# One-hots with the step index innermost, from 16-bit operands, in a graph kernel's count and sort

### Which function is being tuned?

```python
def _L1_gnn_ref(h, edge_index, edge_attr, W, a):      # one of the four
    Wh = (h @ W).reshape(N, HEADS, OUT_F)
    e = einsum("ehd,hd->eh", Wh[src], a_src) + einsum("ehd,hd->eh", Wh[dst], a_dst) + edge_attr @ a_edge.T
    attention = softmax(where(e >= 0, e, ALPHA * e), axis=1)
    h_prime = zeros_like(Wh).at[src].add(attention[:, :, None] * Wh[dst])
    return elu(h_prime.reshape(N, HEADS * OUT_F))

h = maximum(_layernorm(x), 0);  x = x + _L0_gnn_ref(h, edge_index, L0_gnn_Wl, L0_gnn_bl, L0_gnn_Wr, L0_gnn_br)
h = maximum(_layernorm(x), 0);  x = x + _L1_gnn_ref(h, edge_index, edge_attr_16, L1_gnn_W, L1_gnn_a)
h = maximum(_layernorm(x), 0);  x = x + _L2_gnn_ref(h, edge_index, L2_gnn_Ws, L2_gnn_bs)   # 5 rounds of max
h = maximum(_layernorm(x), 0);  x = x + _L3_gnn_ref(h, edge_index, L3_gnn_W, L3_gnn_b)
```

### What was edited?

Both one-hots of a chunk are laid out with the 17 steps innermost instead of outermost. The comparison reads a 16-bit copy of the two id parts and a 16-bit iota that is repeated 17 times; three copies ahead of the count make these. TensorE reads the one-hots of a step with a stride of 17 elements, as weights and as the moving operand, and VectorE reads the small one with a stride in the product after the placing. The third one-hot stays as it was.

```diff
-        lo_hot = [take([K, TILES], F16) for s in range(RING)]
+        lo_hot = [take([TILES, K], F16) for s in range(RING)]
...
+        src_hi_h = take([BLOCK_GROUPS * P], F16)
+        src_lo_h = take([BLOCK_GROUPS * P], F16)
...
+        iota_steps = take([P, K], F16)
...
-                  .rearrange("p (k n) -> p k n", k=K) for s in range(RING)]
+                  .rearrange("p (n k) -> p n k", k=K) for s in range(RING)]
...
-                        last = nc.tensor.matmul(count_ps, hi_hot[s][:, k, :], lo_hot[s][:, k, :],
+                        last = nc.tensor.matmul(count_ps, hi_hot[s][:, :, k], lo_hot[s][:, :, k],
...
-                        last = nc.tensor.matmul(delta_ps[:, :, k + 1], hi_hot[s][:, k, :], lo_hot[s][:, k, :],
+                        last = nc.tensor.matmul(delta_ps[:, :, k + 1], hi_hot[s][:, :, k], lo_hot[s][:, :, k],
...
-                                                        lo_hot[s][:, a + j, :], start=False, stop=True)
+                                                        lo_hot[s][:, :, a + j], start=False, stop=True)
...
+            step(v.tensor_copy(src_hi_h[:, 0:STEPS + K], src_hi[:, 0:STEPS + K]))
+            step(v.tensor_copy(src_lo_h[:, 0:STEPS + K], src_lo))
+            step(v.tensor_copy(iota_steps, iota[:].unsqueeze(2).broadcast_to([P, P, K])))
...
-                return v.tensor_tensor(hot, iota[:, 0:width].unsqueeze(1).broadcast_to([P, K, width]),
-                                       value[:, chunk(n)].unsqueeze(2).broadcast_to([P, K, width]), ALU.is_equal)
+                return v.tensor_tensor(hot, iota_steps[:, 0:width, :],
+                                       value[:, chunk(n)].unsqueeze(1).broadcast_to([P, width, K]), ALU.is_equal)
...
-                    one_hot(hi_hot[s], P, src_hi, n)
-                    one_hot(lo_hot[s], TILES, src_lo, n).then_inc(count_hot_made, 1)
+                    one_hot(hi_hot[s], P, src_hi_h, n)
+                    one_hot(lo_hot[s], TILES, src_lo_h, n).then_inc(count_hot_made, 1)
...
-                    step(v.tensor_tensor(place_products, place_ps, lo_hot[s], ALU.mult))
+                    step(v.tensor_tensor(place_products, place_ps, lo_hot[s].rearrange("p t k -> p k t"), ALU.mult))
```

More of the change, by code:

```diff
@@ L229, in build @@
         hi_rows = [take([K * P], I16) for s in range(RING)]
+        src_hi_h = take([BLOCK_GROUPS * P], F16)
+        src_lo_h = take([BLOCK_GROUPS * P], F16)
+        take = carver(U[:].rearrange("p t d -> p (t d)")[:, 2 * BLOCK_GROUPS * P:])
+        iota_steps = take([P, K], F16)
         take = carver(R[:].rearrange("p t d -> p (t d)"))
@@ L1202, in all_hots @@
             def all_hots(s, n, turn):
-                one_hot(hi_hot[s], P, src_hi, n)
-                one_hot(lo_hot[s], TILES, src_lo, n).then_inc(hot_made, 1)
+                one_hot(hi_hot[s], P, src_hi_h, n)
+                one_hot(lo_hot[s], TILES, src_lo_h, n).then_inc(hot_made, 1)
                 dve.wait_ge(hi_rows_loaded[s], turn * 16)
```

### Where does the old version spend its time?

How to read it: one execution, slowest core, us unless ns; L and a number is a source line. 1 busy time by engine, 2 the same in 40 slices (tenths; PEclk the granted TensorE clock), 3 DMA queues, 4 the chain that set the end, 5 groups by cost and what they waited for, 6 DMA issues and landing times.

```text
span 7219.9 us, 129252 instructions
## 1 busy us (share of the span) xinstructions
PE 5993.4 (83%) x37821; PEld 3716.6 (51%) x37822; DVE 5474.2 (76%) x16478; ACT 1242.8 (17%) x2469; POOL 4718.0 (65%) x4567
## 2 busy tenths in 40 slices
PE   2774458489998499978999699996999879995998
PEld 2662225345554355545555355553555445553776
DVE  9888998889998787766877678776887767776223
ACT  0442444111111111111111111111111110000112
POOL 0887777077777477766777677776777767776000
PEclk9786889789999799998999899998999989997999
DMA  1222226233333233333333333332333333333321
GB/s 55 79 81 65 90 91 197 69 91 116 111 114 114 68 128 127 120 120 97 127 127 122 102 119 127 120 125 92 127 127 125 120 98 126 120 124 116 101 82 55
DMA packets 346618, 779.06 MB, mean 108 GB/s; under 512 B 110778, under 2 KB 236504, under 8 KB 310648
## 3 DMA queue, kind: packets, MB, share of 16 engines
q1 hardware_dynamic: 160824, 491.77, 18.3%
q0 software_dynamic: 145920, 249.73, 13.7%
q10 hardware_dynamic: 39744, 36.19, 1.9%
HBM read 409.09 MB, written 368.25 MB: 108 GB/s over the span
## 4 chain that ended last, share of the span: by engine, by line
POOL 32%; PE 24%; issue 19%; DVE 18%; DMA 5%; DVEq 2%; ACT 0%; POOLq 0%; SPq 0%
POOL edge_rows L643 30%; PE psum L811 12%; PE psum L875 4%; PE psum L869 4%; DMA edge_rows<-table,src_i 4%; DVE edge_rows L1518 3%; DVE hot_area L1468 3%; PE psum L860 2%; DVE hot_area L1412 2%; DVE hot_area L1415 2%; POOL R L643 2%; DVE region L1219 1%; DVE region L1148 1%; DVE edge_rows L1148 1%; DVEq L1407 1%
## 5 line engine op out<-in xcount | busy, mean ns | idle before, releaser
L811 PE MATMUL psum<-region,hot_area 128*128 128x384 bf16 (+1 forms) x27600 | 4557.5, 327 | 180.4 <-DVE hot_area L1468 123.8
L811 PEld LDWEIGHTS psum<-region,hot_area 128*128 128x128 bf16 x27600 | 2672.3, 97 | 2064.6 <-DVE hot_area L1468 189.6
L643 POOL DMA_INDIRECT edge_rows<-table,src_i x2990 | 2975.6, 995 | 1035.5 <-issue 911.8
L1468 DVE TENSOR_SCALAR hot_area<-ids_row,node_id 128x512 bf16<-128x512 int16 x6900 | 2331.9, 362 | 203.3 <-PE psum L811 195.4
L1518 DVE SCALAR_TENSOR_TENSOR edge_rows<-edge_rows,key 128x128 f32<-128x128 f32 x3680 | 1260.8, 343 | 544.3 <-DMA edge_rows<-table,src_i 538.8
L647 POOL DMA_INDIRECT payload_sorted<-sorted_sb,dst_i x782 | 869.2, 1112 | 405.4 <-issue 238.1
L643 POOL DMA_INDIRECT edge_rows<-wide_table,dst_i x598 | 685.9, 1147 | 182.2 <-issue 182.2
L1053 ACT ACTIVATE region<-psum 128x384 f32<-128x384 f32 (+1 forms) x1104 | 454.3, 498 | 2026.5 <-PE psum L811 2024.6
L1427 DVE TENSOR_TENSOR region<-region,psum 128x512 f32<-128x512 f32 (+1 forms) x336 | 206.0, 629 | 377.8 <-PE psum L869 375.7
L849 PE MATMUL psum<-hot_area 128*128 128x400 bf16 x992 | 238.4, 395 | 228.8 <-DVE hot_area L1415 228.8
L1053 ACT ACT_TABLE_LOAD x110 | 141.1, 1283 | 1505.8 <-PE psum L811 1504.6
(11 more groups left out here) (286 smaller groups left out, 3712.1 us busy)
## 6 DMA issues: line engine op xcount, KB each, us to landing
running_d<-edge_rows SPq DMA_DIRECT2D x230, 1088.0 KB
hot_area<-pair_counts SPq DMA_DIRECT2D x34, 1600.0 KB
running_s<-edge_rows SPq DMA_DIRECT2D x46, 1088.0 KB
edge_rows<-table,src_i POOLq DMA_INDIRECT x2990
pair_counts<-hot_area SPq DMA_DIRECT2D x200, 200.0 KB
ids_row<-fetched_ids_d ACTq DMA_DIRECT2D x230, 128.0 KB, 3.0
R<-pair_counts SPq DMA_DIRECT2D x16, 1600.0 KB
H<-hi_rows SPq DMA_DIRECT2D x47, 544.0 KB
```

The lines of the kernel that those rows point to most:

```text
L643: pool.indirect_dma_start(out=out_, out_offset=None, in_=table_, in_offset=bass.IndirectOffsetOnAxis(ap=index, axis=0)).then_inc(done, 16)
L811: last = nc.tensor.matmul(fetched_ps[s][j][:, 0:PARTS * width], node_hot[g][:, b, j * P:(j + 1) * P], parts[:, t, :, 0:width], start=t == ...
L1468: made = v.tensor_scalar(node_hot[g][:, b, 0:KP[s] * P], ids_row[s][:], node_id[:, t:t + 1], None, ALU.is_equal)
```

### How long did it take before?

| | us |
|---|---|
| median of three executions | 7228.18 |
| profiled execution | 7221.67 |
| its span in the trace | 7219.9 |
| busy in the span: TensorE / VectorE / GpSimd / ScalarE | 5993.4 / 5474.2 / 4718.0 / 1242.8 |
| one-hots at L1148, 17 x 128, 93 of them | 225.2 |
| one-hots at L1148, 17 x 25, 93 of them | 55.5 |
| scatters of the edges run | from 169.5 to 1275.8 |

### What happened to the run time?

The kernel needs nearly the same time, 0.34% less.

The kernel after takes 7201.94 us in the median (7190.93 to 7212.79), against 7225.95 us before in the same comparison: 24.0 us less, a ratio of 0.9966 with a 95% interval of 0.9957 to 0.9976. One of the ten executions of the kernel before took 23950.0 us, which nothing here explains; without it the median is 7225.75 us. The forecast was 7154 us, with a range of 7132 to 7195 us. The profiled execution has a span of 7194.3 us, against 7219.9 us.

A forecast was written before the change was run, and what follows sets the result against it. VectorE's one-hots were taken to bound the count, with TensorE's placing nearly level in the sort. From 7228 us, minus 66 (count), minus 12 (sort), plus 4 (setup copies) gave 7154 us, range 7132 to 7195 us.

The forecast's parts named there:

- its mechanism: In the one-hot comparisons on VectorE: 16-bit operands with unit step halve the bytes and so, by estimate, the time per element.
- The count: In the count, where VectorE sets the pace: one-hots shortened to 1.21 and about 0.37 us save 1.44 us a chunk, 66 us.
- the setup copies: Ahead of the count: making the 16-bit copies adds about 4 us.
- The sort: In the sort: one-hots shrink by 1.44 us, but only about 0.25 us a chunk is gained, 12 us over 46 chunks.
- the placing as the last to end: In the sort's chunk: TensorE has nearly caught up, so after about 0.25 us saved the placing ends last.
- strided reads seem cheap: On TensorE: placing matmuls with a strided moving operand take 216 ns against 198 ns contiguous, so strided reads cost little.
- Its 0.25 us a chunk: In the sort: the time free before the placing ends last, from placing end 308.35, third hot 308.83, product start 308.75 us.
- The rival of strided weights: Weight loads stop overlapping, 17 matmuls 3.13 us instead of 0.63: count +0.23, sort perhaps +1.5 us a chunk, about 7310; slower 0.05.
- milder penalty: A smaller cost of strided weight loads than the full loss of overlap would leave the time near 7200 to 7230 us.

### Why was the prediction wrong?

The main cause of the outcome: the change gains 55.5 us in the count (56.6 in the trace), as its mechanism promised, and the sort gives more than half of it back, since there the small one-hot is read with a stride on the path that ends the chunk. A chunk of the sort went from 8.83 to 9.70 us, 39.5 us over the sort in the traces; by the times the loss is 31.5 us (55.5 - 24.0). With the sort put back alone the kernel took 7168.05 us, against 7223.58 before; with only the small one-hot put back in the sort it took 7169.07 us; with the small one-hot new and the large one old it took 7200.3 us, the same as the whole change (7201.94 us).

- **The count: right, a little too large.** The forecast was 66 us from one-hots of 1.21 and 0.37 us, less 4 us for the setup copies. They took 1.35 and 0.39 us, and the count's pace fell from 2.84 to 1.57 us a chunk, 58 us over 46 chunks; the three copies took 2.5 us (0.58, 0.58 and 1.29). The sort's first scan came 56.6 us earlier, where the forecast had 62. The count reads both one-hots with a stride as well, and pays nothing for it: TensorE's burst grew from 0.63 to 1.25 us and still fits under VectorE's 1.57. The Trainium skill, "VectorE: DVE Perf Modes", "What auto-detection actually checks", lets a two-source operation handle two elements at a time when all tensors are 16-bit with unit step. The trace agrees: 2176 elements went from 2.42 to 1.35 us, though the rows of 17 have an odd length.
- **The sort: wrong, and in sign.** The forecast was 0.25 us less a chunk, 12 us, measured 0.88 us more, 39.5 us. That shorter one-hots would leave the placing as the last to end was right: VectorE's wait for it grew from 3.4 to 86.4 us. What failed is the step "strided reads seem cheap", by which the sum had no term for the strided reads of the small one-hot. They cost 33.7 us: the sort took 436.7 us from first to last scan, and 403.0 us with that one-hot alone put back, 9.70 and 8.96 us a chunk. The gain of 12 us showed in no run either. Its 0.25 us a chunk was not worked out from the rows given with it: from the end of the last placing matmul to the product's start they have 0.40 us.
- **The row behind that step.** It compared mean durations, 216 ns for matmuls whose moving operand was strided and 198 ns for contiguous ones. Those matmuls overlap, so a mean hides what a matmul adds; the distance from start to start shows it. It also was another stride: 18 elements of 16 bits there, 17 in the change. With the change a step of three placing matmuls went from 0.12 to about 0.145 us, some 0.4 us over the 17 steps of a chunk. With the placing alone given a contiguous one-hot, the trace's chunk fell to 9.35 us and the time to 7189.52 us.
- **A reader that the forecast left out.** VectorE's product after the placing also reads the small one-hot with a stride. It grew from 0.59 to 0.93 us, in the stretch between the placing and the next table, for which the next placing waits. With the product alone given a contiguous one-hot, the trace's chunk fell to 9.42 us, but the time, 7197.89 us, is no further below its own before (23.8 us) than after the whole change (24.0). So the product's own growth is shown, and its share in the chunk by one trace only.
- **The rival of strided weights: real, but small here.** The forecast's way to a slower kernel had 17 matmuls at 3.13 us. They took 1.2 us instead of 0.59 at full clock. With only the large one-hot new in the sort, a chunk took 8.96 us, against 8.87 with none of the change there: the 1.07 us that VectorE saves came back as its waits for TensorE, most likely for these matmuls. The forecast's milder penalty, at 7200 to 7230 us, is where the time came out, but it was named without a mechanism of its own, and the loss lies in the small one-hot's reads.
- **The clock fell too, but is not the origin.** In the sort the granted clock fell from 0.81 to 0.64 on average, so more of a chunk ran at 1.2 GHz instead of 2.4. Short one-hots are not what brings the slow sort: with the comparison slow again (2.43 us) and all strides kept, it ran at 9.72 us a chunk and a clock of 0.67. Nor is the clock most of the loss: among chunks with a granted clock from 0.60 to 0.75 the pace was 8.85 us before (17 chunks) and 9.74 us after (13), 0.89 us more at like clock. After the change the pace was 9.90 us where the clock was under 0.6 (22 chunks), 9.07 from 0.75 to 0.9 (6) and 9.45 above (4). What the lower clock adds was not separated further, nor why it is granted for less of the time.

### What carries over to other kernels?

A layout that suits the writer must be priced at every reader, stage by stage: the same strided one-hots were free in the count, where TensorE had waited 104.3 us for VectorE in 46 chunks, and cost more than they gave in the sort, where two of their readers stand at the end of the chunk. Price a stride by the distance from start to start in a burst, not by the mean duration of overlapping matmuls, and at the stride that the change will have. Where a helper serves two stages, try the change in one of them alone; here the count alone gained 55.5 us and the whole change 24.0 us, each against its own runs of the kernel before.

### What did the runs show of the hardware?

Four runs have the same 17 matmuls of 25 columns with 128x128 weights, in the four combinations of layout. Timeline rows (start us, us) of the sort's bursts, first both contiguous, with the granted clock at 1.00 and then at 0.50:

```profile
110.83 0.59 PE L753 MATMUL psum<-region,edge_rows 128*128 128x25 f16 x17
120.31 0.87 PE L753 MATMUL psum<-region,edge_rows 128*128 128x25 f16 x17
```

Only the weights at a stride of 17 elements, at half clock and at full:

```profile
129.13 1.19 PE L753 MATMUL psum<-region,edge_rows 128*128 128x25 f16 x17
137.19 1.18 PE L753 MATMUL psum<-region,edge_rows 128*128 128x25 f16 x17
```

Only the moving operand at that stride, at half clock and at full:

```profile
131.12 0.97 PE L753 MATMUL psum<-region,edge_rows 128*128 128x25 f16 x17
140.31 0.98 PE L753 MATMUL psum<-region,edge_rows 128*128 128x25 f16 x17
```

Both, in the kernel after, at half clock and at full:

```profile
305.74 1.23 PE L749 MATMUL psum<-region,edge_rows 128*128 128x25 f16 x17
314.08 1.20 PE L749 MATMUL psum<-region,edge_rows 128*128 128x25 f16 x17
```

That is 35 ns a matmul contiguous at full clock (0.59 / 17), 70 with strided weights, 57 with a strided moving operand, and 71 with both: the two do not add up. The strided bursts last the same at either clock, while the contiguous one grows from 0.59 to 0.87 us at half. So in the strided ones the granted clock does not set the pace; that the read of the operand does is likely, but not shown. The Trainium skill, "SBUF — State Buffer", "Door 1: The DMA port swizzle", says that accesses which cross from one 16-byte line to the next pay a penalty. The traces agree in direction for this stride of 34 bytes. But at the 36 bytes of the table's parts, too, every element lies in another such line, and there little of a penalty shows: before the change three placing matmuls, two of them with these parts, take 0.12 us, 41 ns each, against 57 ns at 34 bytes. So by the traces the crossing alone does not account for the cost. No run had a pitch of 18 elements for the one-hots, so whether the odd pitch matters is open.

VectorE's product of 425 elements, one operand in PSUM, took 0.34 us more when its 16-bit operand had a stride of 17 elements (0.93 us, against 0.59). That is 0.8 ns more for each of the 425 elements (0.34 / 425).
